# Another order of the scan numbers' store, the table loads and VectorE's work in tiles 0 to 2 of an embedding tower

## What was changed

On the queue of SyncE, pack 3 is loaded ahead of the first broadcast of row numbers, and the load of the scan numbers of tile 1, with its wait for their store, goes behind the first two pieces of the first scanned table. ScalarE issues that store after the one-hots of tile 0 in place of after those of tile 1 and two waits. VectorE splits the second bias after the gathered sums of tile 0. Its scan one-hot of tile 1 goes from ahead of the products of tile 0 into the loop. In tiles 0 to 2 the scan one-hot of tile t+2 goes behind the gathered sums and the picked scan rows of tile t+1, and the first product of tile t+1 goes ahead of the one-hot of tile t+3 and the weighing of tile t. From tile 3 on the scan one-hot goes ahead of the other. TensorE makes the first pair factors of tile t+1 ahead of the second half of the second layer, and the second pair factors of tiles 1 to 3 lie in ps_left and ps_right.

```diff
--- before.py
+++ after.py
@@ -296,7 +296,7 @@
 
         def own_banks(t, half):
 
-            return half == 1 and (t == 0 or t - 1 in LATE)
+            return half == 1 and t == 0
 
         def factor_banks(t, half):
             return (ps_h2, ps_s) if own_banks(t, half) else (ps_left, ps_right)
@@ -342,21 +342,22 @@
             sp.dma_start(row_dram.rearrange("t n -> (t n)").rearrange("(p x) -> p x", p=P), row_small[:, :]
                          ).then_inc(rows_stored, 16)
             load_pack(2)
+            load_pack(3)
             sp.wait_ge(rows_stored, 16)
             load_rows(0)
-            for q in range(3, PACKS):
-                load_pack(q)
+            load_pack(4)
+            load_pack(5)
             sp.dma_start(ones_sb[:, :], ones.bitcast(bf16)).then_inc(const_in, 16)
             load_dense(0)
             load_rows(1)
             sp.dma_start(W1_sb[:, :, :], W1.rearrange("(k p) n -> p k n", p=P)).then_inc(first_weights_in, 16)
-            sp.wait_ge(scan_stored, 16)
-            load_scan_numbers(1)
             sp.wait_ge(tables_split, 2)
             load_scanned(0, 0)
             sp.dma_start(W2_sb[:, :, :], W2.rearrange("(k p) n -> p k n", p=P)).then_inc(second_weights_in, 16)
             sp.dma_start(W3_sb[:, :], W3.broadcast_to([P, H2])).then_inc(third_weights_in, 16)
             load_scanned(0, 1)
+            sp.wait_ge(scan_stored, 16)
+            load_scan_numbers(1)
             load_scanned(0, 2)
             load_dense(1)
             sp.wait_ge(row_picked, LOOK_AT[0, 2] + 1)
@@ -460,13 +461,13 @@
                           ).then_inc(blocks_stored, 16)
             for q in range(PACKS):
                 onehot_pack(0, q)
+            act.wait_ge(blocks_found, 4)
+            act.dma_start(scan_dram.rearrange("s t n -> s (t n)").rearrange("s (p x) -> p s x", p=P),
+                          scan_small[:, :, :]).then_inc(scan_stored, 16)
             for q in range(PACKS):
                 onehot_pack(1, q)
             act.wait_ge(distances_in_psum, 2 * PACKS)
             load_block_rows(act, 2)
-            act.wait_ge(blocks_found, 4)
-            act.dma_start(scan_dram.rearrange("s t n -> s (t n)").rearrange("s (p x) -> p s x", p=P),
-                          scan_small[:, :, :]).then_inc(scan_stored, 16)
             copy_sums(0)
             copy_right(0, 0)
             copy_right(0, 1)
@@ -645,13 +646,6 @@
             dve.scalar_tensor_tensor(scan_small[:, 1, :], scan_block[:, :], -float(SCAN_ROWS), scan_number[:, :],
                                      ALU.mult, ALU.add).then_inc(blocks_found, 1)
             sum_pack(2)
-            dve.wait_ge(second_bias_in, 16)
-            step(dve.tensor_copy(b2_parts[:, :], b2_sb[:, :]))
-            step(dve.tensor_tensor(b2_rest[:, :], b2_sb[:, :], b2_parts[:, :], ALU.subtract))
-            step(dve.tensor_copy(b2_second[:, :], b2_rest[:, :]))
-            dve.tensor_copy(b2_parts[32:64, :], b2_rest[32:64, :]).then_inc(bias_split, 1)
-            dve.tensor_tensor(b2_parts[64:96, :], b2_rest[64:96, :], b2_second[64:96, :], ALU.subtract
-                              ).then_inc(bias_split, 1)
             sum_pack(3)
             split_packs(1)
             pick_rows(0, 0)
@@ -662,12 +656,17 @@
             pick_rows(0, 2)
             sum_gathered(0)
             split_gathered(0)
-            build_scan_onehot(1)
+            dve.wait_ge(second_bias_in, 16)
+            step(dve.tensor_copy(b2_parts[:, :], b2_sb[:, :]))
+            step(dve.tensor_tensor(b2_rest[:, :], b2_sb[:, :], b2_parts[:, :], ALU.subtract))
+            step(dve.tensor_copy(b2_second[:, :], b2_rest[:, :]))
+            dve.tensor_copy(b2_parts[32:64, :], b2_rest[32:64, :]).then_inc(bias_split, 1)
+            dve.tensor_tensor(b2_parts[64:96, :], b2_rest[64:96, :], b2_second[64:96, :], ALU.subtract
+                              ).then_inc(bias_split, 1)
             multiply_pairs(0, 0)
             multiply_pairs(0, 1)
             pick_rows(1, 0)
             pick_rows(1, 1)
-            dve.wait_ge(third_weights_in, 16)
 
             for t in range(TILES - 1):
                 ahead = t + 2 < TILES
@@ -675,18 +674,25 @@
                     sum_scanned(t, 0)
                     sum_scanned(t, 1)
                     pick_rows(t + 1, 2)
+                    if t == 0:
+                        build_scan_onehot(1)
+                        dve.wait_ge(third_weights_in, 16)
                     sum_scanned(t, 2)
                     split_scanned(t)
+                    if t:
+                        sum_gathered(t + 1)
+                        split_gathered(t + 1)
+                    for j in range(scan_looks(t + 1)):
+                        pick_scan_rows(t + 1, j)
+                    if t == 0:
+                        sum_gathered(t + 1)
+                        split_gathered(t + 1)
+                    build_scan_onehot(t + 2)
+                    multiply_pairs(t + 1, 0)
                     if t + 3 >= MEASURED:
                         build_onehot(t + 3)
-                    build_scan_onehot(t + 2)
-                    for j in range(scan_looks(t + 1)):
-                        pick_scan_rows(t + 1, j)
-                    sum_gathered(t + 1)
-                    split_gathered(t + 1)
+                    pick_rows(t + 2, 0)
                     weigh_tile(t)
-                    multiply_pairs(t + 1, 0)
-                    pick_rows(t + 2, 0)
                     multiply_pairs(t + 1, 1)
                     pick_rows(t + 2, 1)
                 else:
@@ -703,10 +709,10 @@
                     if ahead:
                         pick_rows(t + 2, 1)
                     multiply_pairs(t + 1, 1)
+                    if ahead:
+                        build_scan_onehot(t + 2)
                     if t + 3 < TILES:
                         build_onehot(t + 3)
-                    if ahead:
-                        build_scan_onehot(t + 2)
             weigh_tile(TILES - 2)
             for c, ps in enumerate((ps_h2, ps_left)):
                 dve.wait_ge(h2_in_psum, TILES + c)
@@ -877,8 +883,8 @@
                         look_up_scanned(t + 1, j)
                     second_layer(t, 0)
                     transposed_sums(t + 1)
+                    pair_factors(t + 1, 0)
                     second_layer(t, 1).then_inc(h2_in_psum, 1)
-                    pair_factors(t + 1, 0)
                     look_up(t + 2, 0)
                     pair_factors(t + 1, 1)
                     look_up(t + 2, 1)
```

## The program it belongs to

```python
e = jnp.stack([tbl_f[ids[:, f]] for f in range(32)], axis=1)   # 2048 x 32 x 64
s = jnp.sum(e, axis=-1)
z = s[:, ROW] * s[:, COL]                                       # 496 pairs
h = jnp.concatenate([z, dense_ctx], axis=1)                     # 2048 x 512
h = jnp.maximum(h @ W_top1 + b_top1, 0.0)                       # 512 units
h = jnp.maximum(h @ W_top2 + b_top2, 0.0)                       # 256 units
y = h @ W_top3
```

## Where the time went without the edit

| | us |
|---|---|
| time, median of 3 runs (lowest to highest) | 188.55 (187.46 to 189.26) |
| the profiled execution's own time | 188.36 |
| its span in the trace | 186.6 |
| TensorE matmul busy | 145.9 (78%) |
| VectorE busy | 119.0 (64%) |
| ScalarE busy | 78.4 (42%) |
| GpSimd busy | 109.7 (59%) |

### One profiled run, no edit

The page is one execution under the profiler, slowest core; times in us unless marked ns, Lnnn a source line. Parts: engine busy times, 40 slices in busy tenths (PEclk is TensorE's granted clock), DMA queues, the critical chain, the costliest instruction groups (busy, mean ns, idle before and its releaser), DMA issues.

```text
span 186.6 us, 2448 instructions
## 1 busy us (share of the span) xinstructions
PE 145.9 (78%) x888; PEld 107.0 (57%) x888; DVE 119.0 (64%) x229; ACT 78.4 (42%) x106; POOL 109.7 (59%) x112
## 2 busy tenths in 40 slices
PE   0008990378991989966996679999999999999994
PEld 0004330235761856755575556877878787788883
DVE  4997479926568569955599947637736863651301
ACT  2008990030781025830449126638656664324030
POOL 2877777777777778735774077788777875000000
PEclk9999999999999799998799999999999999999999
DMA  6999999569999999833112062421641011000000
GB/s 205 398 210 282 368 390 302 101 189 329 383 294 380 392 333 343 331 139 125 23 32 54 9 226 76 112 74 22 218 123 32 13 26 32 0 0 0 4 0 2
DMA packets 12449, 30.65 MB, mean 164 GB/s; under 512 B 3510, under 2 KB 7638, under 8 KB 10518
## 3 DMA queue, kind: packets, MB, share of 16 engines
q1 hardware_dynamic: 7872, 26.48, 41.4%
q0 software_dynamic: 3456, 3.55, 8.4%
q10 hardware_dynamic: 1110, 0.48, 1.4%
HBM read 30.21 MB, written 0.13 MB: 163 GB/s over the span
## 4 chain that ended last, share of the span: by engine, by line
PE 45%; DMA 29%; DVE 13%; ACT 5%; issue 4%; SPq 2%; ACTq 1%; DVEq 0%
DMA scan_all<-scan_dram 11%; PE ps_h1b L811 11%; PE ps_others L829 9%; PE ps_h1a L811 9%; DMA rows<-in_tbl 9%; DMA scan_dram<-scan_small 4%; ACT onehot L423 4%; PE ps_look L763 4%; PE ps_pairs L750 3%; DMA block_rows<-block_parts 3%; PE ps_pairs L799 3%; DVE scan_onehot L527 2%; PE ps_look L734 2%; DVE onehot L517 2%; DMA number_and_count<-in_ids_slots 2%
## 5 line engine op out<-in xcount | busy, mean ns | idle before, releaser
L406 POOL DMA_INDIRECT gathered<-in_tbl,index x108 | 109.5, 1014 | 47.1 <-issue 32.0
L811 PE MATMUL ps_h1a<-z,W_sb 128*128 128x256 f32 x128 | 33.0, 401 | 1.9 <-DVE z L579 1.1
L829 PE MATMUL ps_others<-W_sb,h 128*128 128x256 f32 x120 | 31.1, 405 | 0.0
L811 PE MATMUL ps_h1b<-z,W_sb 128*128 128x256 f32 x128 | 30.7, 385 | 0.0
L811 PEld LDWEIGHTS ps_h1a<-z,W_sb 128*128 128x128 f32 x128 | 24.3, 198 | 7.9 <-issue 3.9
L811 PEld LDWEIGHTS ps_h1b<-z,W_sb 128*128 128x128 f32 x128 | 23.3, 190 | 4.2 <-issue 1.5
L829 PEld LDWEIGHTS ps_others<-W_sb,h 128*128 128x128 f32 x120 | 23.4, 205 | 3.3
L590 DVE TENSOR_REDUCE scan_sums<-rows 128x33 f32<-128x2112 f32 x9 | 21.0, 2349 | 5.8 <-DMA W_sb<-in_W 3.9
L423 ACT ACTIVATE onehot<-ps_pairs,number_and_count 128x1024 bf16<-128x1024 f32 x12 | 13.4, 1115 | 20.7 <-PE ps_pairs L750 20.1
L538 DVE SCALAR_TENSOR_TENSOR picked<-row_all,number_and_count,ps_look 128x512 bf16<-128x512 uint8 x24 | 17.7, 741 | 6.3 <-PE ps_look L734 6.3
L750 PE MATMUL ps_pairs<-block_rows,distance_sb 3*128 3x256 bf16 x48 | 9.8, 339 | 14.9 <-DMA block_rows<-block_parts 13.7
(11 more groups left out here) (74 smaller groups left out, 149.6 us busy)
## 6 DMA issues: line engine op xcount, KB each, us to landing
rows<-in_tbl SPq DMA_DIRECT2D x9, 1056.0 KB, 19.4
rows<-in_small_tables SPq DMA_DIRECT2D x6, 1152.0 KB, 8.5
block_all<-block_dram SPq DMA_DIRECT2D x4, 768.0 KB, 11.6
scan_all<-scan_dram SPq DMA_DIRECT2D x5, 384.0 KB, 4.0
gathered<-in_tbl,index POOLq DMA_INDIRECT x108, 4.9
row_all<-row_dram SPq DMA_DIRECT2D x8, 192.0 KB
W_sb<-in_W SPq DMA_DIRECT2D x1, 1024.0 KB, 20.0
ones_sb<-in_ones SPq DMA_DIRECT2D x1, 536.0 KB, 14.6
```

Of the source, the lines that this page charges most:

```text
L406: pool.indirect_dma_start(gathered[:, b, n, :], None, tables[GATHERED[f]], bass.IndirectOffsetOnAxis(index[:, t * TILE_CHUNKS + c, f:f + 1 ...
L811: last = pe.matmul(ps_h1[n // 2][:, n % 2 * TB:(n % 2 + 1) * TB], W1_sb[:, k, n * P:(n + 1) * P], z[:, b, k, :], start=(k == 0), stop=(k = ...
L829: last = pe.matmul(out_units, h1[:, k, c * P:(c + 1) * P], W2_sb[:, k, :], start=False, stop=(k == KT - 1))
```

## Measured

Change in run time: -5.4%.

The changed kernel takes 178.18 us (median of 4 runs, 178.05 to 178.4), where the kernel before takes 188.57 us (median of 4, 187.46 to 189.26). The ratio is 0.9456, with a 95% interval from 0.9408 to 0.9503: faster by 5.4%, or 10.4 us. Measured again in the sessions of the experiments, the kernel before took 186.96 us (the median of those 12 of its 19 runs that lie within 1.5% of the fastest, 185.37 us) and 187.26 us (7 runs), so the gain is 9 to 10.4 us. The profiled execution of the changed kernel took 178.4 us and its span is 176.6 us, 10.0 us less than before.

A forecast was written before the change was run, and what follows sets the result against it. Bound in turns by transfers and VectorE until about 80 us, then by TensorE. Tile 0's 6.5 us and tile 1's 2 us, with nothing from tile 2, sum to 8.5 us, so 180.0 us; 8 chances in 10 for 175.5 to 185.5.

The forecast's parts named there:

- Filling the DMA gap: DMA engines, 33 to 42 us: filling the gap moves 1.9 MB and brings the scanned table forward by about 5.5 us.
- The wait of 4.24 us for the table: TensorE, tile 0: its wait of 4.24 us for the first scanned table goes.
- the product behind it: TensorE, behind the wait for the table: the product of 3.18 us runs in 1.9 us, as the others do.
- 1 us more: Tile 0's first product no longer stands behind a 3.22 us wait; less 1.7 us of bias work, about 1 us gained.
- tile 0 was put at 6.5 us: Tile 0: sum of the earlier table, the faster product behind it and the earlier first product, 6.5 us gained.
- Tile 1 was put at 2 us: Tile 1: 4.9 us of one-hots and wait go behind scan rows and gathered sums; about 2 us stays after give-back.
- The work between the two products: One-hot and weighing between the products, early factors no longer hidden: 2.5 to 3 us given back in each tile.
- Tile 2 was put at nothing: Tile 2: 2.9 us moved without a wait, less 2.5 to 3 us given back, leaves nothing.
- the later tiles: Tiles after tile 2: gain some 0.4 us each at most.
- The strongest way to a slower kernel: W1 and table pieces slow each other, last piece near 56 us, 2.7 us lost in two tiles: 191 us; slower 0.04.

## Review

### Why the prediction was right

It said 180.0 us and named the right parts; the kernel takes 178.18 us. Two causes make up the gain, and they help each other. The first is the gap of the DMA engines, which the early store and the table loads that no longer wait for it fill. These are the windows from 33 to 42 us before and after (busy us of each engine, then TensorE's granted clock, the DMA share, which can read a little over 1, and GB/s):

```profile
33.00:42.00 9.00, 5.19 (x40) 2.92 (x40) 5.35 (x15) 1.57 (x3) 6.87 (x8) 1.00 0.54 143
33.00:42.00 9.00, 4.85 (x36) 2.85 (x40) 7.50 (x19) 1.36 (x3) 6.75 (x8) 1.00 1.05 329
```

With the transfers put back alone, the kernel took 185.28 us in place of 178.18. The second is the order of VectorE's work, and of TensorE's with it: with the old order in the loop put back alone, it took 184.83 us. Against the kernel before as measured beside these runs (186.96 us), the transfers alone thus gain 2.1 us, or 1.1%, and the order alone 1.7 us, or 0.8%, where both gain about 9 us, and 10.4 us in the session of the result. The prediction added the gains of tile 0 and tile 1 as if each stood for itself; that either cause alone gives so little was not in it.

The second part of the first layer, which needs both products, starts in tiles 1, 2 and 3 at these times in the traces (us):

| | tile 1 | tile 2 | tile 3 | tile 1 to 2 | tile 2 to 3 | span |
|---|---|---|---|---|---|---|
| before | 69.87 | 93.70 | 114.14 | 23.83 | 20.44 | 186.6 |
| order in the loop alone | 71.67 | 91.61 | 111.55 | 19.94 | 19.94 | 183.1 |
| transfers alone | 64.32 | 91.03 | 111.47 | 26.71 | 20.44 | 183.9 |
| both (the changed kernel) | 64.53 | 85.07 | 105.05 | 20.54 | 19.98 | 176.6 |

(Single executions: that of before took 188.36 us, 1.4 us more than its later median. The bias work, the scan one-hot of tile 1 and the wait for W3 are in their new places in all but the first, and no run moves them back alone.) The table says where the two meet. The transfers bring tile 1 forward by 5.5 us. But the load of the scan numbers of tile 3 comes only 3.3 us earlier (79.5 and not 82.8 us), and in the old order it stands ahead of the transposed sums, so that tile 1 takes 2.9 us more and half the gain is lost. The new order takes that wait off TensorE's path. The order alone, in turn, reaches that point of tile 1 1.8 us later than before. The table lands when it did, TensorE waits 5.26 us for it and not 4.24, and its clock then stays low for longer (0.50 and not 0.68 from 62 to 64 us).

Point by point:

- Filling the DMA gap was said to move 1.9 MB and to bring the table forward by 5.5 us. Measured are (329 - 143) GB/s over 9 us, 1.7 MB, and 4.5 us (last piece at 51.5 and not 56.0 us). Right, a little too large.
- The wait of 4.24 us for the table was to go wholly; 1.29 us of it stayed. That the product behind it would take 1.9 and not 3.18 us was right (1.89), with the granted clock at 1.00 in place of 0.52.
- 1 us more was added for an earlier start of tile 0's first layer. It starts 0.6 us earlier (42.47 and not 43.09 us) and its last group 1.6 us (52.07 and not 53.64), but this was no term of its own, since TensorE then waits for the table in both kernels. With the transfers put back alone that group started at 52.67 us, and the wait only grew to 5.26 us. The look-up behind the wait moves by 4.5 us, as the table does. In all, tile 0 was put at 6.5 us and gives 5.3: 4.5 for the table and 1.3 for the clock, less some 0.5 in the order behind them.
- Tile 1 was put at 2 us, 4.9 us removed less 2.5 to 3 given back, and gives 3.3. This term was sized too small, and left out the clock. In the kernel before TensorE sat idle for 2.18 and 0.88 us in tile 1, the granted clock was 0.50 from 88 to 90 us, and 8 matmuls of the second layer took 3.29 us:

```profile
84.67 0.83 PE L780 MATMUL ps_others<-picked,ones_sb 128*96 128x256 bf16 x6 [2.18 <-DVE scan_picked L551]
...
86.86 3.29 PE L829 MATMUL ps_others<-W_sb,h 128*128 128x256 f32 x8
```

  In the changed kernel they take 1.89. With these 1.4 us, and the give-back at its upper end, 4.9 - 3.0 + 1.4 is 3.3; the split is an estimate.
- The work between the two products was said to cost 2.5 to 3 us in each tile. Part of it is seen as a wait: the second part of the first layer waits 1.74 and 1.14 us for it in tiles 2 and 3. With the first product alone put back behind the weighing the time was 177.96 us, the same within what these runs can tell; that move gains nothing as a whole. It loses in tile 2, where the old place brings the next tile's second part 1.1 us earlier, and saves TensorE a wait of 2.51 us and a lowered clock at the end of tile 1.
- Tile 2 was put at nothing and gives 0.5 us, the later tiles at up to 0.4 us each, which the sum left out; they give 0.9 us in the spans. TensorE's wait of 0.39 us for the scan one-hot goes in two of them, and with this order alone put back the time was 179.45 us.
- The strongest way to a slower kernel, table loads and W1 holding each other up, did not come: W1 was not waited for, and the last piece landed at 51.5 us. Its 191 us holds the 2.7 us of work between the products (1.81 and 0.85) once, though it names two tiles; with two it is 194.

That the time came out so close is partly luck: tile 0 was put 1.2 us too high and tile 1 1.3 us too low, which cancel, and what is left are the 0.5 us of tile 2 and the 0.9 us of the later tiles.

The prediction took the early store and the free loads as one. The store left 8.3 us earlier (at 20.6 and not 28.9 us), the first piece 13.9. Each does it alone: with the loads back behind the early store the kernel took 178.25 us, with the store back late and the loads free 178.18 us. The early issue near 24 us was no term of its own: with the loads behind the early store the first piece left at 32.5 us, and the time was the same. SyncE's issue of that piece lasts 3.40 us at 23.8 us, where before it lasted 0.47 us at 37.65 us.

The Trainium skill's page "TensorE: Matmul & The Clock Gate", section "What's actually happening", says that the engine's clock has just two states, 1.2 GHz and 2.4 GHz, and that activity releases it from the lower one. This case's traces agree: windows show 0.50 behind idle time and 1.00 in steady work, and the 8 matmuls take 3.62 us at the first and 1.89 at the second. Windows between the two, such as 0.88 from 84.6 to 88 us in the kernel before, hold a change.

### What to carry to other kernels

Look for the stretch where the DMA engines run half empty just ahead of one where they are full. Here 1.7 MB put there brought the last piece behind it forward by 4.5 us, and it hardly mattered which load went first. Then follow the gain to the next in-order wait. A load whose landing moves less than the work does becomes the new stop, so place the wait for it behind all that does not need it; here each step alone gave 2.1 and 1.7 us, where both gave 9 to 10.4.

When TensorE waits some us, count the work behind the wait at the lower clock as well. And an engine that gets to a wait earlier gains nothing while what it waits for stays: the first layer that ended 1 us earlier only made the wait 1 us longer.

### What the runs showed of the hardware

- Behind waits of TensorE of 4.24, 4.66 and 5.26 us, and of 2.51 us in one run, its granted clock was 0.50 to 0.54; behind waits of 1.29, 1.42 and 1.74 us it stayed at 1.00. After the wait of 5.26 us it was low for about 6 us (0.50, 0.50, 0.55 in the windows from 59.8 to 66 us), which cost about 2.6 us.
- The granted clock read 1.00 from the start to 46 us in both kernels, through a wait of TensorE of 6.72 us. Yet six matmuls of the transposed sums at 36 us took 1.48 us, as they did elsewhere at 0.50, and 0.82 us later on, and the first 8 matmuls of the first layer took 3.52 us before and 2.56 us after, where the next 8 took 1.99. The speed of like matmuls tells there what the reading does not.
- The issue of a 1 MB load on SyncE's queue took 0.47 us where the DMA share was 0.42 (34 to 40 us, before), and 3.40 us where it was 1.03 (20 to 30 us, changed kernel). With the loads behind the early store, the three pieces of the next table took 9.07 us to issue, where the changed kernel took 7.30. SyncE does not get to its next wait during that time.
